# Pairwise dots of 32 features: loads of four units in even and odd halves, a ring of three, and a first group of 4 units

**Profiler page.** How to read it: one execution, slowest core, us unless ns; L and a number is a source line. 1 busy time by engine, 2 the same in 40 slices (tenths; PEclk the granted TensorE clock), 3 DMA queues, 4 the chain that set the end, 5 groups by cost and what they waited for, 6 DMA issues and landing times.

```text
span 722.0 us, 36745 instructions
## 1 busy us (share of the span) xinstructions
PE 533.6 (74%) x16384; PEld 520.3 (72%) x16384; DVE 482.9 (67%) x1016; ACT 405.5 (56%) x1017; POOL 0.2 (0%) x4
## 2 busy tenths in 40 slices
PE   5876876777777776877878678686786766777765
PEld 5876876767677776877868678576786766777765
DVE  3686766668666676675767757577585766757665
ACT  3565655556555565564656646465474655645554
POOL 0000000000000000000000000000000000000000
PEclk9999999999999999998999999999999999999999
DMA  9999999999999999999999999999999999999995
GB/s 371 428 415 427 433 427 432 426 428 429 429 427 431 428 429 429 428 429 429 427 432 428 429 431 428 429 431 429 428 429 429 429 428 430 428 430 428 429 427 224
DMA packets 23660, 304.73 MB, mean 422 GB/s; under 512 B 4320, under 2 KB 4320, under 8 KB 5024
## 3 DMA queue, kind: packets, MB, share of 16 engines
q1 hardware_dynamic: 23072, 303.55, 98.9%
q10 hardware_dynamic: 576, 1.05, 0.4%
HBM read 268.44 MB, written 36.14 MB: 422 GB/s over the span
## 4 chain that ended last, share of the span: by engine, by line
DMA 78%; PE 19%; issue 1%; DVE 1%; SPq 0%; DVEq 0%
DMA x<-x_t 78%; PE gram L105 19%; DVE packed L120 0%; SPq L177 0%; DVE packed L122 0%; DVEq L67 0%; DVE whole L120 0%; SPq L184 0%; SPq L183 0%
## 5 line engine op out<-in xcount | busy, mean ns | idle before, releaser
L105 PE MATMUL gram<-x 128*64 128x64 f32 x16384 | 533.6, 229 | 181.1 <-DMA x<-x_t 153.4
L105 PEld LDWEIGHTS gram<-x 128*64 128x64 f32 x16384 | 520.3, 144 | 194.2 <-DVE packed L122 172.9
L120 DVE COPY packed<-gram 32x512 f32<-32x512 f32 x504 | 343.3, 681 | 230.7 <-PE gram L105 223.1
L120 ACT COPY packed<-gram 32x512 f32<-32x512 f32 x504 | 291.2, 578 | 306.0 <-PE gram L105 303.1
L122 DVE COPY packed<-gram 32x192 f32<-32x192 f32 x504 | 170.1, 337 | 0.0
L122 ACT COPY packed<-gram 32x192 f32<-32x192 f32 x504 | 154.3, 306 | 0.0
L120 DVE COPY whole<-gram 32x512 f32<-32x512 f32 x8 | 5.4, 681 | 2.5 <-PE gram L105 2.5
L120 ACT COPY whole<-gram 32x512 f32<-32x512 f32 x8 | 4.6, 578 | 3.5 <-PE gram L105 3.5
L120 ACT ACT_TABLE_LOAD x1 | 1.3, 1283 | 0.8 <-PEq L245 0.8
L245 POOL MEMSET const-bfloat16-1.0<- 128x1 bf16 x1 | 0.1, 102 | 0.0
L245 POOL MEMSET const-uint8-127<- 128x1 uint8 x1 | 0.1, 102 | 0.0
## 6 DMA issues: line engine op xcount, KB each, us to landing
x<-x_t SPq DMA_DIRECT2D x126, 2048.0 KB, 17.8
dots<-packed SPq DMA_DIRECT2D x60, 304.0 KB, 13.7
dots<-packed SPq DMA_DIRECT2D x60, 240.0 KB, 16.8
x<-x_t SPq DMA_DIRECT2D x4, 1024.0 KB, 11.0
whole_dots<-whole ACTq DMA_DIRECT2D x4, 256.0 KB, 7.1
dots<-packed SPq DMA_DIRECT2D x4, 152.0 KB, 15.1
dots<-packed SPq DMA_DIRECT2D x4, 120.0 KB, 16.8
dots<-packed SPq DMA_DIRECT2D x4, 76.0 KB, 2.5
```

Of the source, the lines that this page charges most:

```text
L105: last = nc.tensor.matmul(own, x[:, b, cols], x[:, b, cols], start=True, stop=True)
L120: done = copy(to[:, 0:FOURS, :, :], dots)
```

**Timings so far.**

| | before |
|---|---|
| measured time | 723.99 us (723.74 to 724.19) |
| the profiled execution | 723.84 us, span 722.0 us |
| TensorE matmul busy | 533.6 us (74%) |
| VectorE busy | 482.9 us (67%) |
| ScalarE busy | 405.5 us (56%) |
| moved by DMA | 304.73 MB, mean 422 GB/s over the span |
| chain that ended last | DMA of x 78%, TensorE 19% |

**Computes.**

```python
# r_x: (16384, 32, 128) float32
def reference(x):
    B, N, D = x.shape
    dot = jnp.einsum('bnd,bmd->bnm', x, x)
    iu, ju = jnp.triu_indices(N, k=1)
    return dot[:, iu, ju]          # (16384, 496)
```

**Modification.** A load now holds four units (4 MB) and is issued as two DMAs, one for the even and one for the odd partitions, which both count on one semaphore. The ring holds three loads (twelve units instead of eight). The first load, and the last, are issued as four DMAs of one unit each. TensorE's first four units stand ahead of its loop. A group's eight stores are now issued two behind each of the first four parts of the loads after it, so the last full group's stores stand among the four parts of the last load. The first group has 4 units instead of 8 and the last 8 instead of 4. SyncE's program is unrolled.

```diff
--- before.py
+++ after.py
@@ -13,6 +13,8 @@
 SAMPLES_PER_TILE = PARTITIONS // FEATS
 TILE_COLS = SAMPLES_PER_TILE * FEATS
 PAIR_COLS = 2 * FEATS
+
+
 
 
 TILES_PER_UNIT = 16
@@ -20,12 +22,13 @@
 UNIT_DOTS = TILES_PER_UNIT * PAIR_COLS
 SAMPLES_PER_UNIT = TILES_PER_UNIT * SAMPLES_PER_TILE
 UNITS = BATCH // SAMPLES_PER_UNIT
-UNITS_PER_LOAD = 2
+UNITS_PER_LOAD = 4
+HALVES = 2
 LOADS = UNITS // UNITS_PER_LOAD
 LOAD_COLS = UNITS_PER_LOAD * UNIT_COLS
-LOAD_RING = 4
+LOAD_RING = 3
 RING = LOAD_RING * UNITS_PER_LOAD
-TURNS = UNITS // RING
+TURNS = (UNITS - UNITS_PER_LOAD) // RING
 SLOTS = 4
 COPIERS = 2
 
@@ -40,8 +43,8 @@
 
 
 UNITS_PER_GROUP = 16
-FIRST_UNITS = 8
-LAST_UNITS = 4
+FIRST_UNITS = 4
+LAST_UNITS = 8
 WHOLE_UNITS = 4
 PACKS = 2
 LAST_START = UNITS - WHOLE_UNITS - LAST_UNITS
@@ -55,7 +58,7 @@
 TILE_SIZE = ROWS * sum(WINDOWS)
 OUT_SIZE = TILE_SIZE * (BATCH // SAMPLES_PER_TILE - WHOLE_TILES)
 LOADS_PER_GROUP = UNITS_PER_GROUP // UNITS_PER_LOAD
-STORES_PER_LOAD = 2
+STORES_PER_PART = 2
 
 ORDER = [0, 4, 1, 5, 2, 6, 3, 7]
 
@@ -75,8 +78,9 @@
 
 
 
+        first_loaded = [sem(f"first_loaded{u}") for u in range(UNITS_PER_LOAD)]
         x_loaded = [sem(f"x_loaded{b}") for b in range(LOAD_RING)]
-        second_loaded = {b: sem(f"second_loaded{b}") for b in (0, LOAD_RING - 1)}
+        later_loaded = [sem(f"later_loaded{u}") for u in range(1, UNITS_PER_LOAD)]
         dots_ready = sem("dots_ready")
 
 
@@ -88,23 +92,29 @@
 
         @block.tensor
         def _(pe):
+            def dots(b, units):
+
+                for n in range(COPIERS):
+                    pe.wait_ge(copied[n], units + 1)
+                for t in range(TILES_PER_UNIT):
+                    for half in range(TILE_COLS // PAIR_COLS):
+                        cols = slice(t * TILE_COLS + half * PAIR_COLS, t * TILE_COLS + (half + 1) * PAIR_COLS)
+                        own = gram[half * PAIR_COLS:(half + 1) * PAIR_COLS, b % SLOTS, t * PAIR_COLS:(t + 1) * PAIR_COLS]
+                        last = nc.tensor.matmul(
+                            own, x[:, b, cols], x[:, b, cols], start=True, stop=True)
+                last.then_inc(dots_ready, 1)
+
+            for u in range(UNITS_PER_LOAD):
+                pe.wait_ge(first_loaded[u], 16)
+                dots(RING - UNITS_PER_LOAD + u, u)
             with pe.Fori(0, TURNS) as turn:
                 for b in range(RING):
-                    load, unit = divmod(b, UNITS_PER_LOAD)
+                    part, unit = divmod(b, UNITS_PER_LOAD)
                     if unit == 0:
-                        pe.wait_ge(x_loaded[load], turn * 16 + 16)
-                    elif load in second_loaded:
-                        pe.wait_ge(second_loaded[load], turn * 16 + 16)
-
-                    for n in range(COPIERS):
-                        pe.wait_ge(copied[n], turn * RING + b + 1)
-                    for t in range(TILES_PER_UNIT):
-                        for half in range(TILE_COLS // PAIR_COLS):
-                            cols = slice(t * TILE_COLS + half * PAIR_COLS, t * TILE_COLS + (half + 1) * PAIR_COLS)
-                            own = gram[half * PAIR_COLS:(half + 1) * PAIR_COLS, b % SLOTS, t * PAIR_COLS:(t + 1) * PAIR_COLS]
-                            last = nc.tensor.matmul(
-                                own, x[:, b, cols], x[:, b, cols], start=True, stop=True)
-                    last.then_inc(dots_ready, 1)
+                        pe.wait_ge(x_loaded[part], turn * (HALVES * 16) + HALVES * 16)
+                    elif part == LOAD_RING - 1:
+                        pe.wait_ge(later_loaded[unit - 1], turn * 16 + 16)
+                    dots(b, turn * RING + UNITS_PER_LOAD + b)
 
         def in_group(buffer, tiles, rows, n):
 
@@ -173,15 +183,19 @@
 
         @block.sync
         def _(sp):
-            def load(b, n):
-                sp.dma_start(x[:, b * UNITS_PER_LOAD:(b + 1) * UNITS_PER_LOAD, :].rearrange("p u c -> p (u c)"),
-                             x_t[n]).then_inc(x_loaded[b], 16)
-                if b in second_loaded:
-                    sp.sem_inc(second_loaded[b], 16)
-
-            def load_parts(b, n):
-                sp.dma_start(x[:, b * UNITS_PER_LOAD, :], x_t[n, :, 0:UNIT_COLS]).then_inc(x_loaded[b], 16)
-                sp.dma_start(x[:, b * UNITS_PER_LOAD + 1, :], x_t[n, :, UNIT_COLS:]).then_inc(second_loaded[b], 16)
+            def place(part):
+                return x[:, part * UNITS_PER_LOAD:(part + 1) * UNITS_PER_LOAD, :].rearrange("p u c -> p (u c)")
+
+            def load_half(part, n, half):
+                sp.dma_start(place(part)[half::HALVES, :], x_t[n, half::HALVES, :]).then_inc(x_loaded[part], 16)
+                if part == LOAD_RING - 1 and half == 0:
+                    for u in range(1, UNITS_PER_LOAD):
+                        sp.sem_inc(later_loaded[u - 1], 16)
+
+
+            def load_unit(n, u, loaded):
+                sp.dma_start(x[:, RING - UNITS_PER_LOAD + u, :],
+                             x_t[n, :, u * UNIT_COLS:(u + 1) * UNIT_COLS]).then_inc(loaded, 16)
 
             def store(first, tiles, buffer, q):
                 size = ROWS * WINDOWS[q] * tiles
@@ -189,44 +203,37 @@
                 windows = packed[q:PARTITIONS:FOURS, buffer, (SHARED * q + 1) * tiles:(SHARED * q + 1 + WINDOWS[q]) * tiles]
                 sp.dma_start(to.rearrange("(p c) -> p c", p=ROWS), windows).then_inc(stored[buffer], 16)
 
-            def load_free(n, b, in_parts=False):
-
+
+            def wait_free(n):
                 sp.wait_ge(dots_ready, (n - LOAD_RING + 1) * UNITS_PER_LOAD)
-                if in_parts:
-                    load_parts(b % LOAD_RING, n)
-                else:
-                    load(b % LOAD_RING, n)
-
-
-            def loads_and_stores(n, copied_units, first, tiles, buffer, last=False):
-                for b in range(LOADS_PER_GROUP):
-                    load_free(n + b, b, last and b == LOADS_PER_GROUP - 1)
-                    if b == 0:
-                        wait_copied(sp, copied_units)
-                    for q in ORDER[b * STORES_PER_LOAD:(b + 1) * STORES_PER_LOAD]:
-                        store(first, tiles, buffer, q)
-
-            def group_turn(turn, last=False):
-                for buffer in range(PACKS):
-
-                    loads_and_stores(
-                        turn * (PACKS * LOADS_PER_GROUP) + buffer * LOADS_PER_GROUP,
-                        turn * GROUP_TURN - UNITS_PER_GROUP + FIRST_UNITS + buffer * UNITS_PER_GROUP,
-                        turn * (GROUP_TURN * TILES_PER_UNIT) - GROUP_TURN * TILES_PER_UNIT + FIRST_TILES + buffer * TILES_PER_GROUP,
-                        TILES_PER_GROUP, buffer, last and buffer == PACKS - 1)
-
-            load_parts(0, 0)
-            for b in range(1, LOAD_RING):
-                load(b, b)
-            for b in range(LOAD_RING):
-                load_free(LOAD_RING + b, b)
-            loads_and_stores(LOADS_PER_GROUP, FIRST_UNITS, 0, FIRST_TILES, 1)
-            with sp.Fori(1, GROUP_TURNS) as turn:
-                group_turn(turn)
-            group_turn(GROUP_TURNS, True)
-            wait_copied(sp, LAST_START)
-            for q in ORDER:
-                store((LAST_START - UNITS_PER_GROUP) * TILES_PER_UNIT, TILES_PER_GROUP, 0, q)
+
+            for u in range(UNITS_PER_LOAD):
+                load_unit(0, u, first_loaded[u])
+            for n in range(1, LOAD_RING):
+                for half in range(HALVES):
+                    load_half(n - 1, n, half)
+            for n in range(LOAD_RING, LOADS):
+
+                group, other = divmod(n - LOAD_RING, LOADS_PER_GROUP)
+                wait_free(n)
+                parts = HALVES if n < LOADS - 1 else UNITS_PER_LOAD
+                for part in range(parts):
+                    if n < LOADS - 1:
+                        load_half((n - 1) % LOAD_RING, n, part)
+                    elif part == 0:
+                        load_unit(n, part, x_loaded[LOAD_RING - 1])
+
+                        sp.sem_inc(x_loaded[LOAD_RING - 1], 16)
+                    else:
+                        load_unit(n, part, later_loaded[part - 1])
+                    behind = other * HALVES + part
+                    if behind == 0:
+                        wait_copied(sp, FIRST_UNITS + group * UNITS_PER_GROUP)
+                    for q in ORDER[behind * STORES_PER_PART:(behind + 1) * STORES_PER_PART]:
+                        if group == 0:
+                            store(0, FIRST_TILES, 1, q)
+                        else:
+                            store(FIRST_TILES + (group - 1) * TILES_PER_GROUP, TILES_PER_GROUP, (group - 1) % PACKS, q)
             wait_copied(sp, LAST_START + LAST_UNITS)
             for q in ORDER:
                 store(LAST_START * TILES_PER_UNIT, LAST_TILES, 1, q)
```

**Forecast.** DMA engines bound it: from 707 us, 2.7 MB take 6.3 us to 713.4, plus 4 us: span 717.4, or 719.5 to 720.2 if stores overtake. Taken: 718.1 plus 1.9 outside, 720.0 us, range 717.8 to 722.9.

**After the run.** Slower: a run takes 1.0% more time than it did.

The changed kernel takes 731.55 us (four runs, 730.11 to 732.16) against 724.09 us in the same comparison: a ratio of 1.010, 95% interval 1.0086 to 1.0113. I had forecast 720.0 us.

The account below looks back on a forecast made before the run.

Parts of the forecast that it names:

- Whole loads of 4 MB should start no gap: Long middle: at each load's issue some 14 us of transfers are queued against 4 units of 2 us, so no gap.
- The beginning should stay: Start of the kernel: the first load is the same 1 MB, so no change in time there.
- The DMA engines are 64% busy at the end, so there is time to be had: End, from 707 to 718 us before the change: engines only 64% busy at 239 GB/s, so the end can give time.
- The last part lands again near 707, and one unit and its copies follow: End: after the last part, 1.9 us of unit and 1.4 us of copies end at 710.4, instead of 716.1.
- Stores overtake loads: End: the last group's stores pass the last part by 1.1 to 1.7 MB; it lands at 710 to 711.
- The other side: Long middle: 32 KB rows or 4 MB bursts lower the rate to 424 GB/s, about 728 us; slower given 0.06.
- The DMA engines bound the kernel: Between 100 and 680 us the DMA engines are always busy at 429 GB/s; TensorE needs 435 of 580 us.
- the same bytes move: Whole kernel: the change moves the same 304.7 MB as before.

**Why the prediction was wrong.**

**The main cause.** The changed kernel is 1.0% slower, 731.55 against 724.09 us, because TensorE may start only when four units (4 MB) have landed on all 16 DMA engines, and the place of a load is given back only after all four are computed. At times the next load is then issued so late that the queues of the faster engines run empty. With the same ring of twelve units, the same groups and the same order at the end, but TensorE starting on two units as soon as they have landed and two released at a time, the kernel took 724.83 us; the same DMAs with four-unit waits took 733.97 us. With the early start alone, and release still by four, it took 724.75 us, so in this ring it is the late start that costs. In the other direction, the kernel before with nothing changed but its loads released two at a time took 734.00 us against 723.95.

**"Whole loads of 4 MB should start no gap": the step that failed.** I set some 14 us of queued transfers against four units of 2 us, for an average engine. But a landing is that of the slowest engine, and the fastest was ahead of it by 5 to 12 us in the second half of the run (the load ending with unit 240 landed 15.1 us behind an even pace of 429 GB/s on the slowest, 5.8 us on the fastest); that much is missing from its queue. Four units took 7.7 us, and 9 to 10 us where TensorE had waited and its granted clock had fallen to 0.5. So at 648.4 us, when a load was issued, the fastest engine had 1.2 us left in its queue and the slowest 11.6, not 14. Then a dry queue costs more than its gap, since the packets that follow are slow: from 500 to 690 us, where the rate was 422 instead of 429 GB/s, engines with nothing under way account for 0.3 us, lengthened load packets for 3.9 us, against 0.6 us before.

**"The beginning should stay": true of the loads up to unit 24, not of TensorE.** I looked at the first 1 MB load alone. But TensorE then waited 6.0 us for the first whole 4 MB load, and paused five times from 30 to 60 us, 9.8 us in all, most likely for its own program, which is longer now (four units ahead of a loop of twelve, instead of a loop of eight). The sixteenth unit was done at 62.6 us instead of 48.2, and the load that waited for it came late: 406 instead of 431 GB/s from 60 to 100 us. This is not the main cause: with the loads cut by columns that stretch ran at 426 GB/s and the kernel still took 733.97 us.

**"The DMA engines are 64% busy at the end, so there is time to be had": wrong.** The share is a mean of 16. In the kernel before most engines had done the last full group's stores by 711 us, but the slowest at 718 us, and then it had the last group's stores to 721 us: it was busy to the end. I also read from TensorE's unbroken last 7.7 us that all loads had landed soon after 707; the slowest engine brought the last unit at 711.7, just ahead of its use. With a full engine setting the end, the order of the last DMAs is worth nothing. Both ways of it were run: the kernel before with four stores between the last load's two parts took 724.17 against 723.95 us, and the changed kernel with all eight behind its last load 730.75 against 731.55.

**"The last part lands again near 707, and one unit and its copies follow": wrong.** The slowest engine brought the last part at 721.6. TensorE stood at 707.5 with eight units to do, 16.7 us in a row, since a whole load of four units had landed only then. The two ends met.

**"Stores overtake loads": not what the times say.** I read that from stores landing in 13.7 and 16.8 us where a load took 17.8. A group's eight stores count on one semaphore, so the counts of fast engines for later stores fill in for the slow engine's: of the last full group's eight in the kernel before, seven steps of 16 counts are full by 710.6 us and the eighth at 718.3. The landing time of a store on a shared semaphore is too early by this. The Trainium skill tells of the same effect for two DMAs in flight on one semaphore ("DMA: Bandwidth & Descriptors", section "Why a DMA increments its semaphore by 16 and not by 1"). The span of 719.5 to 720.2 us that I drew from it also does not add up: a last part at 710 to 711 us, 1.9 us of matmuls, 1.4 us of copies and 4 us behind them give 717.3 to 718.3.

**The other side, as I had put it.** I gave 6% to a lower rate in the middle, from rows of 32 KB or bursts of 4 MB, with 424 GB/s and 728 us. A loss near that size in the middle did happen, not from bursts as such but through waits on 4 MB. The rows' half is not: with 16 KB rows and the same waits the kernel took 733.97 us, 2.4 us more than with rows of 32 KB. The Trainium skill advises against two transfers to disjoint partition halves and for one transfer on 128 partitions ("DMA: Bandwidth & Descriptors", "Rules for kernel authors"); no run here had one transfer of 4 MB, so that is not tested.

**What was right.** The DMA engines bound the kernel, the same bytes move, and the first 24 units landed no later than before.

**What stays open.** Why one engine is slower, and why it fell behind faster with four-unit waits even where the others lost nothing (from unit 36 to 144 by 3.9 us with loads cut by columns, by 1.6 us before). How much of the loss the lower clock added in the changed kernel, 0.91 against 0.95 from 100 to 500 us, was not run; the loss occurs without it, in the kernel before with its loads released in pairs. Nor were the two effects of the late start parted in the changed kernel, the holes in the middle and the eight units left at 707.5 us: the early start removes both. The holes alone suffice in the kernel before, 734.00 us with its old order at the end.

**What to carry to other kernels.**

Count a ring's lead in time for the fastest DMA engine, not in bytes. From what is queued, subtract one load's landing step, the compute time of what a wait covers, and how far the slowest engine lags. A bigger ring with a coarser wait can have less lead than a small one: here twelve units with four-unit waits took 733.97 us, eight with two-unit waits 723.95. Give each half its own semaphore and start on it. And before moving work into idle DMA time at the end, look whether the idle share is all engines for part of the time or all but one of them: if one is full, another order of the same bytes does not help, as in both kernels here.

**What the runs showed that I had not expected.**

- One of the 16 engines falls steadily behind: the last count of a load came 2.4 us behind the first at unit 24 and 8.0 us at the end of the kernel before.
- A queue that ran dry restarts slowly: between 62 and 66 us of the changed kernel fifteen packets of 32 KB took 0.7 us more each on average than the usual 1213 ns.
- Packets of 32 KB ran at 27.0 GB/s on an engine, those of 16 KB at 26.8 (32768 B in 1213 ns, 16384 B in 611 ns).
- On the first pass through its program TensorE paused after every 126 matmul records, for 1.2 to 2.7 us between 30 and 60 us of the changed kernel, while the load queues were full.
